# The causal mask of the packed score groups added on TensorE, and the high half of the hidden rows made on VectorE

**Profile.** How to read it: one execution, slowest core, us unless ns; L and a number is a source line. 1 busy time by engine, 2 the same in 40 slices (tenths; PEclk the granted TensorE clock), 3 DMA queues, 4 the chain that set the end, 5 groups by cost and what they waited for, 6 DMA issues and landing times.

```text
span 2662.8 us, 49859 instructions
## 1 busy us (share of the span) xinstructions
PE 2550.0 (96%) x18366; PEld 1353.9 (51%) x18366; DVE 1845.7 (69%) x4847; ACT 1583.7 (59%) x2595; POOL 677.2 (25%) x1308
## 2 busy tenths in 40 slices
PE   8769999999999999999999999999999999999989
PEld 5634554545555454554545455454545545455544
DVE  4777767767675777767577776767767676676751
ACT  4375656647465664756567475665746566574752
POOL 2242221313222131322213132221312213132220
PEclk9579999999999999999999999999999999999989
DMA  5313131231313113131311313132231312213110
GB/s 178 93 47 72 45 76 45 50 75 33 88 39 83 33 47 82 37 92 33 81 40 45 84 37 84 37 70 55 45 84 37 84 37 64 61 41 80 37 29 16
DMA packets 310915, 159.51 MB, mean 60 GB/s; under 512 B 188304, under 2 KB 280464, under 8 KB 310160
## 3 DMA queue, kind: packets, MB, share of 16 engines
q1 hardware_dynamic: 308544, 155.28, 24.6%
q10 hardware_dynamic: 2128, 1.06, 0.2%
HBM read 46.69 MB, written 16.78 MB: 24 GB/s over the span
## 4 chain that ended last, share of the span: by engine, by line
PE 79%; DVE 11%; issue 4%; ACT 3%; POOL 2%; DMA 0%; SPq 0%; ACTq 0%; POOLq 0%; DVEq 0%
PE dense L871 23%; PE score L839 17%; PE dense L889 17%; PE score L941 4%; PE dense L909 4%; DVE score L1196 4%; PE trans L789 4%; DVE pt_lo L1082 4%; PE value L960 2%; PE trans L909 2%; PE trans L871 2%; PE value L962 1%; PE dense L1005 1%; PE value L1022 1%; PE trans L770 1%
## 5 line engine op out<-in xcount | busy, mean ns | idle before, releaser
L661 ACT ACTIVATE probs<-trans,small 128x512 f32<-128x512 f32 (+1 forms) x704 | 518.4, 739 | 341.5 <-PE trans L789 330.1
L889 PE MATMUL dense<-w_hi,g_all 128*128 128x512 f16 x2048 | 643.5, 379 | 0.0
L1082 DVE TENSOR_TENSOR pt_lo<-probs,pt_hi 128x512 f16<-128x512 f32 (+1 forms) x704 | 471.9, 671 | 224.7 <-PE value L962 166.8
L871 PE MATMUL dense<-h_all,w_hi 128*128 128x512 f16 x1920 | 573.3, 380 | 1.4 <-DVE h_all L1064 1.4
L521 POOL TENSOR_SCALAR_AFFINE_SELECT probs<-probs 128x128 f32<-128x128 f32 (+2 forms) x704 | 309.3, 440 | 1035.3 <-ACT probs L661 1033.3
L1196 DVE CUSTOM_DVE_ANT_0 score<-score,mask_wide 128x512 f32<-128x512 f32 (+3 forms) x1024 | 484.0, 510 | 65.5 <-PE score L941 64.7
L609 ACT ACTIVATE pt_hi<-probs 128x512 f16<-128x512 f32 (+1 forms) x704 | 409.3, 581 | 43.1 <-POOL probs L521 43.0
L889 PE MATMUL dense<-w_lo,g_all 128*128 128x512 f16 x1024 | 387.8, 379 | 0.0
L871 PE MATMUL dense<-h_all,w_lo 128*128 128x512 f16 x960 | 364.6, 380 | 0.0
L647 ACT ACTIVATE probs<-dense,b,small 128x512 f32<-128x512 f32 x240 | 186.5, 777 | 276.4 <-PE dense L871 276.2
L889 PEld LDWEIGHTS dense<-w_hi,g_all 128*128 128x128 f16 x2048 | 195.7, 97 | 194.1
(11 more groups left out here) (168 smaller groups left out, 3326.3 us busy)
## 6 DMA issues: line engine op xcount, KB each, us to landing
stacks<-g_all SPq DMA_DIRECT2D x360, 128.0 KB, 2.4
xn<-in_x SPq DMA_DIRECT2D x64, 256.0 KB, 2.9
out<-att SPq DMA_DIRECT2D x64, 256.0 KB, 2.1
base<-in_x SPq DMA_DIRECT2D x60, 256.0 KB, 2.8
g_all<-in_L_cond_W SPq DMA_DIRECT2D x4, 2048.0 KB, 10.9
stacks<-w_hi SPq DMA_DIRECT2D x24, 128.0 KB, 2.4
stacks<-max_rows SPq DMA_DIRECT2D x128, 4.0 KB, 1.9
h_all<-row_parts SPq DMA_TRANSPOSE x96, 3.1
```

Source lines behind the costliest of these rows:

```text
L661: act.activation(probs[:, g % 3, 0:width], trans_ps[g % 2][:, 0:width], ACT.Exp, bias=log_p, scale=exp_scale).then_inc(exp_done, 1)
L871: last = pe.matmul(ps[:], ws[:, k, j * P:(j + 1) * P], hs[:, k], start=(k == 0 and n == 0), stop=(k == DK - 1 and n == 2))
L889: mm = pe.matmul(ff_bank(t)[:], gsrc[:, j, t * P:(t + 1) * P], wsrc[:, j], start=(n == 0), stop=(n == F_MMS - 1))
L1082: dve.tensor_tensor(pt_lo[:, g % 2, 0:width], probs[:, g % 3, 0:width], pt_hi[:, g % 3, 0:width], ALU.subtract).then_inc(p_low, 1)
```

**Old kernel.**

| | before |
|---|---|
| median of 3 runs (lowest to highest) | 2664.16 us (2663.09 to 2664.56) |
| the profiled execution: time, span, mean granted TensorE clock | 2664.56 us, 2662.8 us, 0.978 |
| busy: TensorE, VectorE, ScalarE, GpSimd | 2550.0 us (96%), 1845.7 us (69%), 1583.7 us (59%), 677.2 us (25%) |
| chain of work that ended last | TensorE 79%, VectorE 11%, issue 4%, ScalarE 3% |
| distance between the starts of dense matmuls of 512 columns at clock 1.00 | 0.22 us |
| VectorE, row maximum of 128 keys | 256 x 324 ns, and 140 ns for the read of the accumulator |
| VectorE, row maximum of 512 keys | 256 x 693 ns, and the same 140 ns |
| TensorE's wait for the row maximum ahead of the guard matmul (L934) | 11.4 us |

**Reference program.**

```python
h = layernorm(x, gamma1, beta1)
Q, K, V = heads(h @ Wq + bq), heads(h @ Wk + bk), heads(h @ Wv + bv)
scores = einsum('bhqd,bhkd->bhqk', Q, K) / sqrt(D_HEAD)
attn = softmax(where(causal, scores, -inf), axis=-1)
x1 = x + heads_back(attn @ V) @ Wo + bo
h2 = layernorm(x1, gamma2, beta2)
x2 = x1 + gelu(h2 @ W1 + b1, exact) @ W2 + b2
return x + g * (x2 - x)          # g: one gate score per item
```

**Patch.** Three things change together. In the packed groups (two or four heads), TensorE adds the mask of the diagonal block by one more matmul per head, identity x mask in bfloat16, accumulated onto the last 128 columns of that head's scores. VectorE then takes the maxima of all heads of a packed group in one `tensor_reduce` straight from PSUM, in place of one add-mask-and-maximum instruction per head; groups of one head stay as they were. And the high half of the hidden rows, `gelu * scale` rounded to float16, goes from ScalarE to VectorE, just ahead of the low half. A second 128 x 128 identity, in bfloat16, is built at the start.

```diff
--- before.py
+++ after.py
@@ -38,7 +38,7 @@
 MASKED = -1e30
 LOWEST = -3e38
 
-COLS, BIASES, LATE, CONSTS = 2, 3, 6, 12
+COLS, BIASES, LATE, CONSTS = 2, 3, 6, 14
 
 
 GROUPS = [(qt, h0, max(1, TT // (qt + 1) if qt < 2 else 1))
@@ -234,6 +234,7 @@
         bo_row, b2_row = sb("bo_row", [P, C]), sb("b2_row", [P, C])
         mask_wide = sb("mask_wide", [P, T], BF16)
         mask = mask_wide[:, T - P:T]
+        ident_b = sb("ident_b", [P, P], BF16)
         ident_h = sb("ident_h", [P, P], F16)
         ident = sb("ident", [P, P])
         ones = w2_lo[:, FJ - 1, C // 2:].bitcast(F32)
@@ -469,12 +470,15 @@
             pool.memset(ones, 1.0).then_inc(consts_made, 1)
             pool.memset(ident[:], 0.0).then_inc(consts_made, 1)
             pool.memset(mask_wide[:], 0.0).then_inc(consts_made, 1)
+            pool.memset(ident_b[:], 0.0).then_inc(consts_made, 1)
             pool.memset(ident_h[:], 0.0).then_inc(consts_made, 1)
             pool.memset(log_p, LOG_P).then_inc(consts_made, 1)
             pool.memset(v_all[:, :, :, DH:DH + 1], 1.0).then_inc(consts_made, 1)
             pool.memset(v_all[:, :, :, DH + 1:DH + 2], 0.0).then_inc(consts_made, 1)
-            pool.wait_ge(consts_made, 9)
+            pool.wait_ge(consts_made, 10)
             pool.affine_select(out=ident_h[:], in_=ident_h[:], compare_op=ALU.not_equal, fill=1.0, base=0,
+                               pattern=[[-1, P]], channel_multiplier=1).then_inc(consts_made, 1)
+            pool.affine_select(out=ident_b[:], in_=ident_b[:], compare_op=ALU.not_equal, fill=1.0, base=0,
                                pattern=[[-1, P]], channel_multiplier=1).then_inc(consts_made, 1)
             pool.affine_select(out=ident[:], in_=ident[:], compare_op=ALU.not_equal, fill=1.0, base=0,
                                pattern=[[-1, P]], channel_multiplier=1).then_inc(consts_made, 1)
@@ -646,10 +650,6 @@
                         act.wait_ge(g_low, FJ * f + j - 1)
                     act.activation(probs[:, j % 2], hidden_bank(j)[:], ACT.Gelu, bias=b_1[:, j:j + 1],
                                    scale=inv_s1).then_inc(gelu_done, 1)
-                    act.wait_ge(gelu_done, FJ * f + j + 1)
-                    if j == 0 and not last_item:
-                        act.wait_ge(stacked, 16 * STACK_DMAS * (f + 2))
-                    act.activation(g_hi[:, j], probs[:, j % 2], ACT.Copy, scale=scale[:, 4:5]).then_inc(g_high, 1)
 
             def exps(i, g, first):
                 width = GROUPS[g][2] * (GROUPS[g][0] + 1) * P
@@ -936,12 +936,21 @@
                     return
                 qt, h0, heads = GROUPS[g]
                 width = (qt + 1) * P
+                if heads == 1:
+                    dt, j = divmod(h0, HPT)
+                    pe.matmul(ps[:, 0:width], stacks[0:GUARD_ROW, 0, j, dt, qt * P:(qt + 1) * P],
+                              stacks[0:GUARD_ROW, 1, j, dt, 0:width], start=True, stop=True,
+                              skip_group_check=True).then_inc(scored, 1)
+                    return
                 for a in range(heads):
                     dt, j = divmod(h0 + a, HPT)
-                    last = pe.matmul(ps[:, a * width:(a + 1) * width],
-                                     stacks[0:GUARD_ROW, 0, j, dt, qt * P:(qt + 1) * P],
-                                     stacks[0:GUARD_ROW, 1, j, dt, 0:width], start=True, stop=True,
-                                     skip_group_check=True)
+                    pe.matmul(ps[:, a * width:(a + 1) * width],
+                              stacks[0:GUARD_ROW, 0, j, dt, qt * P:(qt + 1) * P],
+                              stacks[0:GUARD_ROW, 1, j, dt, 0:width], start=True, stop=False,
+                              skip_group_check=True)
+
+                    last = pe.matmul(ps[:, a * width + qt * P:(a + 1) * width], ident_b[:], mask,
+                                     start=False, stop=True, skip_group_check=True)
                 last.then_inc(scored, 1)
 
             def values(i, g, first):
@@ -1143,7 +1152,12 @@
                 dve.scalar_tensor_tensor(w_lo[:, m, k], qkvo_stage[:, m, k], gs[:, m, k:k + 1], w_hi[:, m, k],
                                          ALU.mult, ALU.subtract).then_inc(low_split, 1)
 
-            def hidden_low(f, j):
+            def hidden_parts(f, j, last_item):
+                dve.wait_ge(gelu_done, FJ * f + j + 1)
+                if j == 0 and not last_item:
+                    dve.wait_ge(stacked, 16 * STACK_DMAS * (f + 2))
+                dve.tensor_scalar(g_hi[:, j], probs[:, j % 2], scale[:, 4:5], None,
+                                  ALU.mult).then_inc(g_high, 1)
                 dve.wait_ge(g_high, FJ * f + j + 1)
                 dve.scalar_tensor_tensor(g_lo[:, j], probs[:, j % 2], scale[:, 4:5], g_hi[:, j],
                                          ALU.mult, ALU.subtract).then_inc(g_low, 1)
@@ -1153,7 +1167,7 @@
                     if j < FJ and not last_item:
                         reads(f + 1, j)
                     if j > 0:
-                        hidden_low(f, j - 1)
+                        hidden_parts(f, j - 1, last_item)
                         if not last_item:
                             z_rows(f + 1, Z_STATS.get(j - 1), Z_NORM.get(j - 1))
                     if j < FJ and not last_item:
@@ -1189,13 +1203,15 @@
                     dve.tensor_copy(max_rows[:], score_ps[u % 2][0:2 * NH, 0:P]).then_inc(maxed, 1)
                     return
                 qt, h0, heads = GROUPS[g]
+                dt, j = divmod(h0, HPT)
                 width = (qt + 1) * P
-                for a in range(heads):
-                    dt, j = divmod(h0 + a, HPT)
-                    row = score_ps[u % 2][:, a * width:(a + 1) * width]
-                    last = dve.tensor_tensor_reduce(row, row, mask_wide[:, T - width:T], 1.0, LOWEST, ALU.add, ALU.max,
-                                                    rmax[:, qt % 2, j, dt:dt + 1])
-                last.then_inc(maxed, 1)
+                if heads == 1:
+                    row = score_ps[u % 2][:, 0:width]
+                    dve.tensor_tensor_reduce(row, row, mask_wide[:, T - width:T], 1.0, LOWEST, ALU.add, ALU.max,
+                                             rmax[:, qt % 2, j, dt:dt + 1]).then_inc(maxed, 1)
+                    return
+                ps = score_ps[u % 2][:, 0:heads * width].rearrange("p (a k) -> p a k", a=heads)
+                dve.tensor_reduce(rmax[:, qt % 2, j:j + heads, dt], ps, AX_X, ALU.max).then_inc(maxed, 1)
 
             def context(i, qt, part):
 
```

**Forecast.** The prediction took TensorE to bound the kernel where the change acts. 2664 us plus 36 for the mask matmuls minus 10 given back at the entry to attention made 2690 us, range 2672 to 2706.

**After the run.** New time over old: 1.0056, so slower.

| | before | after |
|---|---|---|
| median (lowest to highest) | 2664.25 us (2663.09 to 2664.56) | 2679.14 us (2677.48 to 2681.01) |
| ratio, 95% interval | | 1.0056 (1.0044 to 1.0068) |
| profiled execution: time, span, mean clock | 2664.56, 2662.8 us, 0.978 | 2677.15, 2675.4 us, 0.980 |
| busy: TensorE, VectorE, ScalarE | 2550.0, 1845.7, 1583.7 us | 2574.3, 1921.0, 1398.9 us |

The kernel is 14.9 us (0.6%) slower. TensorE is busy 24.3 us more, VectorE 75.3 us more, ScalarE 184.8 us less.

A forecast was written before the change was run, and what follows sets the result against it.

The forecast's parts named there:

- TensorE bounds the stretch, so its additions are paid in full: First dense layer's stretch: TensorE busy 20.00 us of 20, so work added there is paid in full; VectorE, ScalarE have slack.
- One mask matmul costs about 73 ns, 54 at least; I take 36 us in all: Packed score groups on TensorE: 512 added 128-column matmuls, 73 ns each from eight score matmuls; 28 to 38 us, 36 taken.
- the lower bound of 28: Low end, in us, of the forecast cost of the 512 mask matmuls on TensorE, range 28 to 38 us.
- The lower bound of 54 ns: Lowest price of one mask matmul on TensorE: a quarter of the 0.22 us between two dense matmuls of 512 columns.
- Some 10 us come back at the entry to attention: Entry to attention: ScalarE arrives one 0.72 us operation earlier, shortening TensorE's waits; 0.6 us per item given back, 10 us.
- The wait for the low halves of the probabilities: TensorE's wait of 24.7 us in the whole kernel, mostly at the entry to attention, expected to shrink with ScalarE arriving earlier.
- On VectorE the parts cancel: VectorE, per item: one reduction per packed group saves some 8.6 us, sixteen multiplications of about 0.54 us add 8.6 us.
- the 138 us of the forecast (8.6 us per item): VectorE's forecast saving from one reduction of about 0.69 us per packed group in place of maxima head by head.
- VectorE could hold up the next step: Smaller danger: both hidden-row halves in series on VectorE delay the next GELU; a 2.8 us step has room for 0.54 us.

**Why the prediction was right in direction and too high in size.**

**The main cause.** The change makes the kernel 14.9 us slower because it puts 512 more matmuls on TensorE, which is full where they are issued. With the mask matmuls alone (maxima head by head, the high half on ScalarE) the kernel took 2692.5 us against 2664.1, 28.4 us more, 55 ns for each matmul. Moving the high half of the hidden rows to VectorE gives 13.5 us of that back (2692.6 to 2679.1, both with the reduction), as it takes one 0.72 us operation of ScalarE out of the path between the last GELU and the first exponentials, once per item. The reduction in place of the maxima head by head changes nothing beside the masks: with it undone, the change took 2678.4 us.

**"TensorE bounds the stretch, so its additions are paid in full": right but for one place.** In the stretch of the first dense layer TensorE was busy 20.00 of 20 us before and after, and each item's stretch grew by 1.53 us with 28 mask matmuls in it; the other four are issued just ahead. But a busy share of 20.00 does not exclude a wait: the first 20 us of the stretch before the change have one of 0.14 us in them, told below, and the mask matmuls fill it. The columns are us, then busy time of TensorE, its weight loads, VectorE, ScalarE and GpSimd, clock, DMA, GB/s.

```profile
1179.90:1199.90 20.00, 20.00 (x109) 9.95 (x108) 17.90 (x80) 11.81 (x16) 2.42 (x8) 1.00 0.25 55
```

**"One mask matmul costs about 73 ns, 54 at least; I take 36 us in all": the step that failed.** The masks cost 28.4 us, close to the lower bound of 28. The 73 ns were the mean of eight score matmuls between two dense ones, 0.59 us. That row had a wait of 0.14 us in it, for VectorE, which was still taking a maximum from the bank that the fifth matmul writes. With VectorE quicker and no masks, the same eight take 0.45 us, 56 ns each. The Trainium skill, page "TensorE: Matmul & The Clock Gate", section "Wait — 56ns, not 53.3ns?", gives 55.6 ns from start to start for 128 columns at full clock; the score matmuls here agree, with 56 ns. The same page, section "Back-to-back issue gap", gives about 81 ns for 128 columns in a stream with a weight load for each matmul, by which, as an estimate, 512 of them would take 41 us; here each of these matmuls loads its own weights and the starts still lie 0.06 us apart, so the measurement decides against that figure for this kernel.

**The lower bound of 54 ns came close by luck.** It was a quarter of the 0.22 us of a dense matmul. Taken out of the change, the masks give 1.92 us per item, 60 ns each: sixteen alternating score and mask matmuls take 0.93 us, where the eight score matmuls alone take 0.45 us. Put into the kernel before, they cost 1.79 us per item, 56 ns each, as the first 0.14 us fills the wait. Why a mask matmul takes 60 ns and not 56 is open.

**"Some 10 us come back at the entry to attention": right in place, a little low.** TensorE's wait for the exponentials fell from 18.7 to 7.3 us, and each item lost 0.75 us, which makes 12.0 us over 16 entries to attention; the whole gain was 13.5 us. I had given each entry 0.6 us where the full 0.72 us operation came off. The other 1.5 us is not explained; the traces put it in the last item, where the granted clock differs from one profiled execution to the next too. With the move made in the last of the 16 steps alone, and no masks added, the kernel took 2650.8 us, 13.4 us under the kernel before: the other fifteen moves bring nothing. Of the kernels run here that keep the mask of the maxima, that one is the fastest. The wait for the low halves of the probabilities, which I had named too, did not change (24.7 us before, 25.8 us after).

**"On VectorE the parts cancel": wrong, without effect on the time.** VectorE is busy 75.3 us more. I had added durations, 324 + 140 ns for each maximum of 128 keys and 451 + 140 ns for 256, but the read of one accumulator overlaps the next maximum: the starts lie 0.25 and 0.38 us apart. So the reduction saves 38.7 us of VectorE's time and not the 138 us of the forecast (8.6 us per item), while the 256 multiplications take 123.3 us; alone, they raise VectorE's busy time by 105.0 us, as they overlap what stands beside them.

**"VectorE could hold up the next step": it can, but not by GELU and not late in the stretch.** I had judged VectorE's room by a row late in the stretch, 13.44 of 20 us busy. The packed maxima are early in it, and there VectorE was already busy 17.90 of 20 us before the change, by the row above. With only the high half moved, in all steps, the kernel took 2656.3 us, 5.5 us more than with the last step moved. VectorE then has no gap where the packed maxima are, and TensorE waits for a score bank: 0.29 us per item. In the change itself this costs nothing, whether the maxima come by one reduction or head by head; the mask matmuls make TensorE arrive later at the bank. So part of what the masks take is time in which TensorE would otherwise have waited: taking them out of the change saves 30.5 us (2679.1 to 2648.6), more than the 28.4 us that they add to the kernel before. The same keeps the reduction from paying: without masks, with the high half on VectorE, it shortens the kernel from 2656.3 to 2648.6 us; with masks it saves nothing.

**Why one item was compared, and not the spans.** The spans of the profiled executions differ by 12.6 us where the medians differ by 14.9. Two kernels that differ only in how the maxima are read (both with the masks, the high half on ScalarE) took 158.72 us for an item in the middle, both of them; in their last attention, where TensorE has gaps (it is busy 11.9 and 11.4 of the last 21 us), the distance between the starts of the last two dense stretches was 140.1 us in one, with a granted clock of 0.81 over those 21 us, and 138.5 us in the other, with 0.94. TensorE's levels are 1.2 and 2.4 GHz; it ran at the lower one for longer in the first. The other items of one kernel agree to 0.02 us, but for one or two that are 0.2 us longer.

**What to carry to other kernels.**

Price an added matmul by the distance between starts in a row that surely holds no wait; a mean over a run of small matmuls that crosses a buffer change can hide one that no list of waits names and no busy share shows. Judge the room on an engine in the steps where the work is added, not elsewhere in the same stretch. Work moved off an engine that is not the bottleneck pays only at the point where the bottleneck waits for it, here one operation of sixteen, so move that one. And before adding work to the full engine to relieve another, undo the relief in thought: here the reduction that the masks were added for was worth nothing beside them.

**What the runs showed of the hardware.**

Maxima by the fused add-and-maximum overlap the read of the accumulator before them: 324 + 140 ns of durations follow each other every 0.25 us, 451 + 140 ns every 0.38 us. A plain reduction of 512 float32 elements from PSUM takes 687 ns for four maxima and 689 ns for two. A multiplication by a per-partition scale from float32 to float16 in SBUF takes 482 ns for 512 elements, less than the two-scalar form with a float32 result (539 ns) by which I had priced it. Matmuls of 128 columns with a 128 x 128 bfloat16 identity, each with its own weight load and accumulated on a region that the float16 matmul just before has written, go almost at the pace of score matmuls alone: sixteen in alternation take 0.93 us, 58 ns each, and eight score matmuls alone 0.45 us, 56 ns each, at a granted clock of 1.00.
